# The scatters of token rows to the experts wait for the last exponential of the router

### What does this kernel compute?

```python
x = hidden_states.reshape(-1, H)
scores = jax.nn.sigmoid(x @ gate_w)
...
_, selected_experts = jax.lax.top_k(masked_scores, K)
weights = jnp.take_along_axis(original_scores, selected_experts, axis=-1)
weights = weights / jnp.sum(weights, axis=-1, keepdims=True)
sel_flat = selected_experts.ravel()
x_exp = jnp.repeat(x, K, axis=0)
sort_idx = jnp.argsort(sel_flat)
xs = x_exp[sort_idx]
...
g = jax.lax.ragged_dot(xs, w_gate, group_sizes)
u = jax.lax.ragged_dot(xs, w_up, group_sizes)
d = jax.lax.ragged_dot(jax.nn.silu(g) * u, w_down, group_sizes)
...
shared = jax.nn.silu(x @ sw_gate) * (x @ sw_up) @ sw_down
return (expert_out + shared).reshape(B, S, H)
```

### What does the change do?

GpSimd waits once, ahead of its loop over the groups, until ScalarE has finished all three exponentials of the logits. The scatters themselves, their order and their waits for the slots of their group stay as they were.

```diff
                 gp.tensor_tensor(down, down, gate_b, ALU.mult).then_inc(folded, 1)
 
+            gp.wait_ge(sc_ready, len(GROUP))
             for g, (first, last) in enumerate(GROUP):
                 gp.wait_ge(slots_ready, g + 1)
                 for t in range(first, last):
```

### What did one profiled run look like?

The page is one execution under the profiler, slowest core; times in us unless marked ns, Lnnn a source line. Parts: engine busy times, 40 slices in busy tenths (PEclk is TensorE's granted clock), DMA queues, the critical chain, the costliest instruction groups (busy, mean ns, idle before and its releaser), DMA issues. The chain is left out here.

```text
span 2126.8 us, 43926 instructions
## 1 busy us (share of the span) xinstructions
PE 1980.9 (93%) x13662; PEld 1308.7 (62%) x13662; DVE 1406.5 (66%) x2929; ACT 1331.4 (63%) x1816; POOL 1356.4 (64%) x800
## 2 busy tenths in 40 slices
PE   7978999999999999999999999999977969999980
PEld 5745666656666666666666666666556747777750
DVE  5866777777777777777777777777336625555548
ACT  2205777777777777777777777777854225555540
POOL 1425777877778777877777777777845743333330
PEclk9968999999999999999999999999988989999995
DMA  6159970000000000000000000000002539999978
GB/s 230 45 235 403 401 281 0 0 0 0 0 0 0 0 0 0 0 0 0 0 0 0 0 0 0 0 0 0 1 34 75 199 129 347 342 346 349 345 249 270
DMA packets 87583, 227.68 MB, mean 107 GB/s; under 512 B 12016, under 2 KB 45040, under 8 KB 87408
## 3 DMA queue, kind: packets, MB, share of 16 engines
q1 hardware_dynamic: 74480, 195.25, 25.4%
q0 software_dynamic: 10752, 29.72, 3.7%
q10 hardware_dynamic: 2304, 2.10, 0.3%
HBM read 125.74 MB, written 101.28 MB: 107 GB/s over the span
## 5 line engine op out<-in xcount | busy, mean ns | idle before, releaser
L721 POOL TENSOR_TENSOR prob_lo<-prob,prob_hi 128x1024 f16<-128x1024 f32 x512 | 1092.7, 2156 | 336.5 <-ACT prob_hi L744 336.4
L793 DVE TENSOR_REDUCE maxes<-ring 128x1 f32<-128x512 f32 x1024 | 648.1, 684 | 246.2 <-PE ring L893 231.0
L742 ACT ACTIVATE prob<-p_s,prob_scale 128x1024 f32<-128x1024 f32 x512 | 571.2, 1116 | 362.3 <-PE p_s L927 361.9
L744 ACT ACTIVATE prob_hi<-p_s,prob_scale 128x1024 f16<-128x1024 f32 x512 | 569.7, 1113 | 0.0
L893 PE MATMUL ring<-kr_hi,qr_hi 64*128 64x512 f32 x1024 | 405.2, 417 | 9.5 <-DVE qc_hi L780 6.7
L893 PE MATMUL ring<-kc_pair,qc_hi 64*128 64x512 f32 x1024 | 388.0, 399 | 0.0
L927 PE MATMUL p_s<-qr_lo,kr_hi 64*128 64x512 f32 x1024 | 298.8, 391 | 0.0
L927 PE MATMUL p_s<-qr_hi,kr_lo 64*128 64x512 f32 x1024 | 297.1, 390 | 0.0
L927 PE MATMUL p_s<-qr_hi,kr_hi 64*128 64x512 f32 x1024 | 281.1, 435 | 0.4 <-ACT prob_hi L744 0.3
L1190 POOL DMA_INDIRECT ranked_out<-y,dest x128 | 122.7, 959 | 216.9 <-DVE y L1494 214.2
L927 PE MATMUL p_s<-qc_lo,kc_one 33*128 33x512 f32 x1024 | 252.9, 392 | 0.0
(11 more groups left out here) (240 smaller groups left out, 2748.1 us busy)
## 6 DMA issues: line engine op xcount, KB each, us to landing
w<-in_experts SPq DMA_DIRECT2D x128, 608.0 KB, 5.5
expert_rows<-zeros SPq DMA_DIRECT2D x129, 526.0 KB, 8.4
rows<-expert_rows SPq DMA_DIRECT2D x128, 131.5 KB, 4.7
got<-ranked_out SPq DMA_DIRECT2D x16, 768.0 KB, 11.2
wqb<-in_wqb SPq DMA_DIRECT2D x8, 768.0 KB, 4.4
x<-in_x SPq DMA_DIRECT2D x1, 2048.0 KB, 8.4
cbar<-in_woT SPq DMA_DIRECT2D x1, 2048.0 KB, 17.0
ranked_out<-y,dest POOLq DMA_INDIRECT x128, 5.2
```

The lines of the kernel that those rows point to most:

```text
L721: gp.tensor_tensor(prob_lo[s % NB][:, :], prob[s % 2][:, :], prob_hi[s % NB][:, :], ALU.subtract).then_inc(lo_ready, 1)
L742: act.activation(prob[s % 2][:, :], p_s[s % 2][:, :], ACT.Exp, bias=prob_scale[:, :], scale=SCALE)
L744: act.activation(prob_hi[s % NB][:, :], p_s[s % 2][:, :], ACT.Exp, bias=prob_scale[:, :], scale=SCALE).then_inc(p_ready, 1)
L793: v.tensor_reduce(maxes[:, at:at + 1], bank[:, :], AX.X, ALU.max).then_inc(ring_used, 1)
```

### How long did it take before?

| | before |
|---|---|
| time, median of 3 runs | 2126.19 us (2125.7 to 2129.45) |
| profiled execution: its own time | 2129.27 us |
| profiled execution: span | 2126.8 us |
| TensorE matmul busy | 1980.9 us (93%) |
| VectorE busy | 1406.5 us (66%) |
| ScalarE busy | 1331.4 us (63%) |
| GpSimd busy | 1356.4 us (64%) |
| granted TensorE clock, mean | 0.961 |

### What was expected?

The prediction took GpSimd's issue of 96 scatters to bound the hand-over to the expert loop. It summed 2126.2 us before, 31.8 us for the later last scatter and 0.2 us for TensorE's clock to 2158.2 us, range 2154.5 to 2162 us.

### Faster or slower?

Run time went up by 1.5%.

| | before | after |
|---|---|---|
| time, median | 2127.6 us (2124.76 to 2132.42, 8 runs) | 2159.55 us (2155.67 to 2161.24, 7 runs) |
| ratio to the kernel before | | 1.0146, 95% interval 1.0133 to 1.0159 |
| profiled execution: span | 2126.8 us | 2159.8 us |
| TensorE, VectorE, ScalarE, GpSimd busy | 1980.9, 1406.5, 1331.4, 1356.4 us | 1984.0, 1406.0, 1332.6, 1356.7 us |

The kernel is 31.95 us slower (2159.55 - 2127.6). No engine has more than 3.1 us more work; the rest is waiting. The timeline of the changed kernel shows where. Columns: start us, length us, engine, line, operation, and in brackets the idle time before it and what ended it. Lines behind the new one count one more than before.

A forecast was written before the change was run, and what follows sets the result against it.

The forecast's parts named there:

- What bounds the stage: Hand-over from router to expert loop: GpSimd's 96 scatters, not the shared expert, set the end; a later last scatter passes straight through.
- The two parts of the sum: GpSimd's scatters: run starts near 1636.5 us with the first 12 queued too; last scatter at 1758.3 us, 31.8 us later.
- The 0.3 us: GpSimd's wake-up between the third exponential's end at 1636.23 us and the first scatter, an estimate of 0.3 us.
- The strongest way to no slowdown: GpSimd's 0.30 us gaps between scatters are contention and vanish: 0.96 us each, about 2127.5 us; chance of within 0.2%: 0.02.
- Nothing else waits: Third group's slots, ready at 1658.56 us, come long before scatter 49 wants them at 1697 us, so they delay nothing.
- the expected 46 us: TensorE's idle stretch ahead of its first matmul on rows was to grow from 14.35 us to about 46 us.
- The clock's share: TensorE's restart after idling: granted clock 0.50 of full speed, before as well, so only 0.2 us was added.
- The size: Whole kernel: 2126.2 us before plus 31.8 us and 0.2 us gives 2158.2 us; chance of slower 0.97.

### Why was the prediction right?

Main cause: GpSimd issues the 96 scatters (the indirect DMAs that send the token rows to the experts) at 1.28 us each, and the loads of rows for the expert loop wait for the last of them. The new wait holds all of them until the router's third and last exponential; it moved the start of the unbroken run of scatters and added 12 scatters to it. From the start of that exponential to the last scatter's issue it was 90.64 us before and 122.59 us after: 31.95 us more. The medians differ by 31.95 us too. That both agree to a hundredth is chance, as the interval of the ratio allows 28 to 34 us.

- **What bounds the stage.** The prediction said that the scatters and not the shared expert set when the expert loop starts, since TensorE had already been idle for 14.35 us when the first rows came. Right: that idle stretch became 44.76 us, and TensorE's first matmul on rows came 32.5 us later. Two runs confirm that the row of issues decides. With the wait ahead of the second group of tokens only, so that just 84 scatters came behind the exponential, the kernel took 2144.5 us, about half of the loss. With 16 scatters more, to a buffer that nobody reads, it took 2181.14 us, and the last scatter came 20.13 us later behind the exponential than in the changed kernel.
- **The two parts of the sum.** The loss was to be the later start of the run of scatters (16.6 us) plus the 12 that had used idle time before (15.2 us). Counted from the exponential, the run started 15.91 us ahead of it before and 0.68 us behind it after, 16.59 us; the run itself took 121.91 us instead of 106.55 us, 15.36 us. The 0.3 us that the prediction put between the end of the exponential and the first scatter came out at 0.30 us (1636.73 to 1637.03 us). An experiment splits the loss in the same way: the run with the 12 left early had its last scatter 16.72 us later than before, by the distance from the exponential. The remaining 31.95 - 16.72 = 15.23 us are the 12 scatters, 1.27 us each. Right.
- **The pace holds in a fresh burst.** The strongest way to no slowdown was that the 0.30 us between scatters would vanish. They did not: 0.96 us of work and 0.30 us between, with 84, 96 or 112 of them in one run (1.286, 1.283 and 1.280 us a step). The few longer ones (1.43 us of work at most) cost 1.6 us of a run in the prediction and about 1.7 us after. Apart from the first of a run, nearly all of them fall between 1675 and 1707 us, both before and after. Some lie beside the loads of weights (in the kernel before the DMA engines are fully busy from 1676 to 1688 us), but others behind them, at 1694.44 and 1703.52 us, where the DMA share is back at 0.3; no run tested what stretches them.
- **Nothing else waits.** The third group's slots were there at 1660.64 us, long before scatter 49. Right. What did move was the shared expert: its last matmuls started 2.1 us later, 0.5 us of it already there when the exponential began, while the granted clock was 0.78 from 1640 to 1644 us (1.00 before) and the matmuls behind the exponential took longer. This was not foreseen and shortened TensorE's idle stretch from the expected 46 us to 44.76 us, without effect on the end. It need not be the change's doing. With all scatters waiting for the second exponential, so that they ran beside the third as before, the clock was 0.75 in the same stretch, and the last matmuls of the shared expert started 81.98 us behind the third exponential, against 82.26 us after and 80.67 us before.
- **The clock's share, put at 0.2 us.** TensorE restarted at the 1.2 GHz level (granted clock 0.50) both before and after, as the prediction said. From the first matmul on rows to the first down product (the experts' last multiplication) it took 11.29 us, against 10.98 us before (1731.99 to 1742.97 us), 0.31 us more, in a single pair of executions. The same stretch took 9.45 us in the kernel that waits for the second exponential, after 13.06 us of idling, so executions alone differ by more than this. The 0.2 us are neither confirmed nor refuted.
- **The size.** 2158.2 us was forecast and 2159.55 us measured. The rise was put at 32.0 us and came out at 31.95 us. The rest is the starting point: three runs of the kernel before gave 2126.19 us, eight gave 2127.6 us. The mechanism was right; that the rise is met to 0.05 us is in part luck, as the interval of the ratio is 2.8 us to either side.

That the wait alone costs nothing measurable was seen with all scatters held for the second exponential instead: the first group went out 17.7 us later, used up the gap ahead of the second, and the kernel took 2127.6 us, ratio 1.0000 (0.9988 to 1.0012).

The Trainium skill (DMA: Bandwidth & Descriptors, Anatomy of one DMA — SWDGE (gpsimd) path) gives a fixed part of about 2.0 us a DMA plus the bytes at 436 GB/s; for one scatter of 128 x 1052 B that is an estimate of 2.3 us. By the Trainium skill (same section) the generation of the descriptors is one of the items of the fixed part. Counted so, the trace has more: from the start of the last scatter to the loads that wait for its landing it is 3.17 us before and 3.35 us after, of which 2.39 us, after, lie behind the scatter's profiled end. The measured distance holds, and SyncE's own share of it is not known. The distance is the same before and after to 0.2 us; the issue pace of 1.28 us is the figure that priced this change.

### What carries over to other kernels?

For a string of DMAs that one engine issues and whose last landing another engine needs, find the last gap in the issue row: a delay ahead of the gap is free up to the gap's length, and a delay of the unbroken run behind it goes to the end one to one (16.59 us of later start and 12 scatters more made 31.95 us here). Price it as the later start plus the issue step times the number of DMAs that used to go out in the gaps. A wait for a value that the work doesn't need is harmless only where the engine has such a gap left.

### What did the runs show of the hardware?

**The restart of TensorE's clock doesn't follow the length of the idle stretch.** From the first matmul on rows to the first down product it took 10.98 us after 14.35 us of idling, 11.29 us after 44.76 us and 11.41 us after 65.03 us, but 9.45 us after 29.41 us (1750.52 to 1759.97 us) and 9.45 us after 13.06 us (1732.87 to 1742.32 us). Two windows of 5 us, 0.5 us and 5.5 us behind the first matmul, show it. Columns: stretch, us, busy of PE, PEld, DVE, ACT, POOL, granted clock, DMA share, GB/s. The kernel after:

```profile
1765.00:1770.00 5.00, 3.29 (x7) 1.64 (x6) 0.34 (x1) 1.89 (x5) 0.00 (x0) 0.50 0.46 115
1770.00:1775.00 5.00, 4.86 (x12) 3.08 (x13) 0.34 (x1) 2.08 (x7) 0.00 (x0) 0.51 0.18 49
```

The one with the wait ahead of the second group of tokens:

```profile
1751.00:1756.00 5.00, 3.32 (x7) 1.64 (x6) 0.34 (x1) 1.86 (x5) 0.00 (x0) 0.51 0.48 113
1756.00:1761.00 5.00, 4.43 (x20) 3.13 (x21) 0.82 (x3) 2.36 (x8) 0.00 (x0) 1.00 0.17 49
```

Both had done the same work up to there, 3.29 and 3.32 us of matmuls in 5 us at a granted clock of 0.50 and 0.51 (1.2 GHz); then the clock stayed at 0.51 in the one and was full (2.4 GHz) in the other. So a difference of up to 2 us in such a restart between two executions is no evidence on a change.

**The expert loop's length varies by itself.** First and last issue of the scatters of results (one for each of the 128 tiles), in the kernel in which all scatters of token rows wait for the second exponential:

```profile
L1191 POOL DMA_INDIRECT ranked_out<-y,dest x128: 954/958/967, 1745.1 to 2062.2; - x128
```

In the changed kernel:

```profile
L1191 POOL DMA_INDIRECT ranked_out<-y,dest x128: 957/959/969, 1778.5 to 2099.4; - x128
```

That is 317.1 us and 320.9 us for the same code, and 322.8 us in the kernel with the wait ahead of the second group. What makes it vary was not tested. In this loop the DMA engines are 97 to 98% busy in the kernel before (from 1760 to 2050 us). With single executions 5.7 us apart behind the change's own stage, the distance from the exponential to the last scatter was the sharper measure of its cost.
